# A four-layer transformer stack on one core: reordered software pipeline, other PSUM banks, and modulation loads on ScalarE's queue

### What does this kernel compute?

```
ada = silu(c) @ W_ada + b_ada            # six rows of 144 per batch: shift, scale, gate, twice
h = norm(x) * (1 + scale_msa) + shift_msa
q, k, v = split(h @ W_qkv + b_qkv)       # 16 heads of 9 channels; layers 1 and 3: q = norm(q), k = norm(k)
attn = softmax(q @ k.T / sqrt(9))
x = x + gate_msa * ((attn @ v) @ W_proj + b_proj)
h = norm(x) * (1 + scale_mlp) + shift_mlp
x = x + gate_mlp * (gelu(h @ W_fc1 + b_fc1) @ W_fc2 + b_fc2)   # 576 hidden channels
```

### Which lines change?

All engines' loops get one iteration fewer and new orders and offsets (b and p are reached one or two indices earlier), other PSUM banks with the matching `*_after` waits, and the modulation loads of the next layers move from the sync engine's queue to the end of ScalarE's iteration. The first layer's loads in `first_loads` keep their t. Cut here: the other `*_after` functions, which change as `s01_after` does, and the middle of the VectorE and GpSimd orders. `first_statistics(t + 1)` stays at the end of VectorE's iteration.

```diff
@@ -57,19 +57,19 @@
-WS_AT = (0, 3, 12, 20)
-WA_AT = 24
-HT_BANK = 2, 1
+WS_AT = (0, 2, 11, 19)
+WA_AT = 23
+HT_BANK = 6, 1
 QKV_BANK = 0, 1
-MT_BANK = 5, 6
+MT_BANK = 5, 4
 AV_BANK = 7, 4
 OB_BANK = 7, 6
-OT_BANK = 3, 6
-PJ_BANK = 2, 2
-S_BANK = (6, 2, 3, 5), (4, 7, 3, 2)
-K_BANK = (3, 2, 7, 5), (3, 4, 5, 6)
-T2_BANK, W_BANK = 6, 4
-F_BANK = 5, 6, 7
+OT_BANK = 2, 6
+PJ_BANK = 3, 3
+S_BANK = (4, 2, 5, 3), (4, 7, 3, 2)
+K_BANK = (2, 7, 6, 3), (6, 4, 2, 5)
+T2_BANK, W_BANK = 7, 5
+F_BANK = 5, 6, 5
 def build(nc, x_in, cT, wcat, wlast, masks, wproj, w2cat, aff, qkaff, ident, out):
@@ -310,8 +310,6 @@
                 if t == 0:
                     next_ws(1)
-                elif t == 3:
-                    sp.wait_ge(mod_out[1], 32 * (L - 1))
...
-            def next_mod1(p):
-                if is_pair(p) and p + PAIRS < NP:
-                    sp.wait_ge(gate_rdy, 2 * p + 2)
-                    load_mod(sp, p // PAIRS + 1, 0, p % PAIRS)
-            def next_mod2(p):
-                if is_pair(p) and p + PAIRS < NP:
-                    sp.wait_ge(gate2_rdy, p + 1)
-                    load_mod(sp, p // PAIRS + 1, 1, p % PAIRS)
             def next_weights(p):
                 if is_pair(p) and p % PAIRS == PAIRS - 1 and p // PAIRS + 2 < L:
@@ -369,18 +356,16 @@
                     sp.dma_start(out[2 * j:2 * j + 2].rearrange("b t c -> t b c"), x[:, 2 * j:2 * j + 2, :]
                                  ).then_inc(out_done, 16)
-            for t in range(NP + 11):
-                stack_rows(2 * t - 5)
-                next_mod1(t - 5)
-                maxima_rows(2 * t - 6)
-                next_mod2(t - 7)
-                stack_rows(2 * t - 4)
-                maxima_rows(2 * t - 5)
+            for t in range(NP + 10):
+                stack_rows(2 * t - 3)
+                maxima_rows(2 * t - 4)
+                stack_rows(2 * t - 2)
+                maxima_rows(2 * t - 3)
                 first_loads(t)
-                next_weights(t - 8)
+                next_weights(t - 6)
                 if t in (WS_AT[1] + 3, WS_AT[2] + 3):
                     next_ws(2 if t == WS_AT[1] + 3 else 3)
-                result(t - 8)
+                result(t - 7)
             sp.wait_ge(out_done, 16 * PAIRS)
...
             def s01_after(b):
                 if b % 2 == 0:
-                    after((oT_read, b - 3), (mT_read, b - 1), (f1_read, b // 2 - 4), (ob_read, b - 3),
-                          (T2_read, b // 2 - 4), (k3_read, b - 3), (s0_read, b - 2))
-                    after((k1_read, b - 2), (s3_read, b - 1), (pj_read, b - 4), (hT_read, b + 2),
-                          (pj_read, b - 5), (s1_read, b - 2))
-                else:
-                    after((av_read, b - 2), (k1_read, b - 2), (w_read, b // 2 - 4), (s0_read, b - 2))
-                    after((ob_read, b - 3), (av_read, b - 3), (k2_read, b - 3), (f2_read, b // 2 - 4),
+                    after((mT_read, b - 1), (s0_read, b - 1), (av_read, b - 3), (k1_read, b - 3),
+                          (s0_read, b - 2))
+                    after((k0_read, b - 2), (s3_read, b - 1), (oT_read, b - 4), (k2_read, b - 3),
+                          (s1_read, b - 2))
+                else:
...
-            for t in range(NP + 8):
-                fc2(t - 7, 1, (3, 4))
-                values(2 * t - 8, 0)
-                query_scores(2 * t - 6, 0)
-                query_scores(2 * t - 6, 1)
-                qkv_mm(2 * t - 3)
-                values(2 * t - 8, 1)
-                key_scores(2 * t - 7, 0)
-                proj(2 * t - 9)
-                ob(2 * t - 8)
-                key_scores(2 * t - 7, 1)
-                values(2 * t - 7, 0)
-                hT(2 * t - 2)
-                oT_tr(2 * t - 8)
-                h2T(t - 6)
-                mT_tr(2 * t - 6)
-                values(2 * t - 7, 1)
-                proj(2 * t - 8)
-                fc1(t - 6, 0)
-                ob(2 * t - 7)
-                fc1(t - 6, 1)
-                query_scores(2 * t - 5, 0)
-                query_scores(2 * t - 5, 1)
-                fc1(t - 6, 2)
-                fc1(t - 6, 3)
-                fc1(t - 6, 4)
-                qkv_mm(2 * t - 2)
-                fc2(t - 6, 0, (0, 1, 2))
-                key_scores(2 * t - 6, 0)
-                key_scores(2 * t - 6, 1)
-                fc2(t - 6, 0, (3, 4))
-                mT_tr(2 * t - 5)
-                hT(2 * t - 1)
-                fc2(t - 6, 1, (0, 1, 2))
-                oT_tr(2 * t - 7)
+            for t in range(NP + 7):
+                values(2 * t - 6, 0)
+                query_scores(2 * t - 4, 0)
+                query_scores(2 * t - 4, 1)
+                qkv_mm(2 * t - 1)
+                values(2 * t - 6, 1)
+                key_scores(2 * t - 5, 0)
+                key_scores(2 * t - 5, 1)
+                ob(2 * t - 6)
+                proj(2 * t - 7)
+                hT(2 * t)
+                values(2 * t - 5, 0)
+                oT_tr(2 * t - 6)
+                h2T(t - 5)
+                mT_tr(2 * t - 4)
+                values(2 * t - 5, 1)
+                proj(2 * t - 6)
+                fc1(t - 5, 0)
+                ob(2 * t - 5)
+                fc1(t - 5, 1)
+                query_scores(2 * t - 3, 0)
+                query_scores(2 * t - 3, 1)
+                fc1(t - 5, 2)
+                fc1(t - 5, 3)
+                fc1(t - 5, 4)
+                qkv_mm(2 * t)
+                fc2(t - 5, 0, (0, 1, 2))
+                key_scores(2 * t - 4, 1)
+                key_scores(2 * t - 4, 0)
+                fc2(t - 5, 0, (3, 4))
+                mT_tr(2 * t - 3)
+                hT(2 * t + 1)
+                fc2(t - 5, 1, (0, 1, 2))
+                oT_tr(2 * t - 5)
+                fc2(t - 5, 1, (3, 4))
...
-            for t in range(NP + 8):
-                copy_otA(2 * t - 9)
-                copy_hA(2 * t - 3)
-                copy_otB(2 * t - 9)
-                exps(2 * t - 8, 3)
-                second_part(2 * t - 5)
-                copy_qk(2 * t - 3)
-                squares(2 * t - 3)
-                copy_oT(2 * t - 8)
-                exps(2 * t - 7, 0)
-                exps(2 * t - 7, 1)
-                copy_v(2 * t - 4)
-                exps(2 * t - 7, 3)
-                exps(2 * t - 7, 2)
-                copy_hA(2 * t - 2)
-                copy_hB(2 * t - 2)
-                copy_otB(2 * t - 8)
-                copy_otA(2 * t - 8)
-                copy_h2B(t - 6)
-                copy_h2A(t - 6)
-                copy_mT(2 * t - 6)
-                copy_oT(2 * t - 7)
-                gelu_table(t - 6)
-                first_part(2 * t - 4)
-                gelu(t - 6, 0)
-                second_part(2 * t - 4)
-                first_part(2 * t - 3)
-                gelu(t - 6, 1)
-                copy_v(2 * t - 3)
-                gelu(t - 6, 2)
-                exp_table(t - 6)
-                copy_qk(2 * t - 2)
-                exps(2 * t - 6, 1)
-                squares(2 * t - 2)
-                copy_mT(2 * t - 5)
-                exps(2 * t - 6, 2)
+            def next_mod1(p):
+                if is_pair(p) and p + PAIRS < NP:
+                    if p == 0:
+                        act.wait_ge(mod_out[1], 32 * (L - 1))
+                    act.wait_ge(gate_rdy, 2 * p + 2)
+                    load_mod(act, p // PAIRS + 1, 0, p % PAIRS)
+            def next_mod2(p):
+                if is_pair(p) and p + PAIRS < NP:
+                    act.wait_ge(gate2_rdy, p + 1)
+                    load_mod(act, p // PAIRS + 1, 1, p % PAIRS)
+            for t in range(NP + 7):
                 copy_hB(2 * t - 1)
-                exps(2 * t - 6, 0)
+                exps(2 * t - 6, 3)
+                copy_otA(2 * t - 7)
+                copy_hA(2 * t - 1)
+                copy_otB(2 * t - 7)
+                second_part(2 * t - 3)
+                copy_qk(2 * t - 1)
+                squares(2 * t - 1)
+                copy_oT(2 * t - 6)
+                exps(2 * t - 5, 0)
+                exps(2 * t - 5, 1)
+                exps(2 * t - 5, 2)
+                copy_hA(2 * t)
+                exps(2 * t - 5, 3)
+                copy_v(2 * t - 2)
+                copy_hB(2 * t)
+                copy_otA(2 * t - 6)
+                copy_otB(2 * t - 6)
+                copy_h2A(t - 5)
+                copy_mT(2 * t - 4)
+                copy_h2B(t - 5)
+                copy_oT(2 * t - 5)
+                gelu_table(t - 5)
+                first_part(2 * t - 2)
+                copy_v(2 * t - 1)
+                gelu(t - 5, 0)
+                second_part(2 * t - 2)
+                first_part(2 * t - 1)
+                gelu(t - 5, 1)
+                gelu(t - 5, 2)
+                exp_table(t - 5)
+                copy_qk(2 * t)
+                exps(2 * t - 4, 2)
+                squares(2 * t)
+                copy_mT(2 * t - 3)
+                exps(2 * t - 4, 0)
+                exps(2 * t - 4, 1)
+                next_mod1(t - 4)
+                next_mod2(t - 7)
```

(168 more changed lines are left out.)

110 lines of the change are left out of this document (20 added, 90 removed).

### What did one profiled run look like?

One profiled execution on the slowest core, in us unless ns is written; L12 is line 12 of the kernel. 1 busy time (PEld: TensorE's weight loads), 2 busy tenths in 40 slices (PEclk: granted clock), 3 DMA queues, 4 the chain that ended last, 5 costly groups with the idle time before them and its releaser, 6 DMA issues.

```text
span 603.3 us, 19683 instructions
## 1 busy us (share of the span) xinstructions
PE 546.8 (91%) x6304; PEld 380.6 (63%) x6304; DVE 471.7 (78%) x1447; ACT 455.8 (76%) x1127; POOL 394.2 (65%) x1100
## 2 busy tenths in 40 slices
PE   6456689999999999999999999999999999999987
PEld 1123346677767766667676677777667666666765
DVE  2645556777999999999888888887989999989531
ACT  1024447878989998889788888878888988888764
POOL 3243334557677778777766655566888899997542
PEclk7855877999999999999999999999999999999999
DMA  8845487775554475384544455495344333333210
GB/s 228 278 61 128 109 180 181 171 176 145 150 114 114 131 133 131 99 209 122 126 117 110 111 131 133 133 194 137 108 122 108 97 90 81 74 72 82 49 32 30
DMA packets 162554, 75.35 MB, mean 125 GB/s; under 512 B 138634, under 2 KB 160266, under 8 KB 162454
## 3 DMA queue, kind: packets, MB, share of 16 engines
q1 hardware_dynamic: 160630, 71.92, 49.2%
q10 hardware_dynamic: 1824, 2.19, 1.2%
HBM read 38.34 MB, written 1.40 MB: 66 GB/s over the span
## 4 chain that ended last, share of the span: by engine, by line
PE 30%; DVE 27%; POOL 15%; issue 12%; DMA 9%; ACT 4%; SPq 1%; DVEq 1%; POOLq 0%; ACTq 0%
DVE mx L1247 11%; DMA qkT<-stack 6%; PE bank L768 5%; PE bank L685 5%; PE bank L631 3%; PE bank L754 3%; PE bank L645 2%; PE bank L668 2%; PE bank L721 2%; DVE stack L1239 1%; POOL x L1549 1%; POOL qy L1493 1%; PE bank L613 1%; POOL bs L1477 1%; POOL qy L1499 1%
## 5 line engine op out<-in xcount | busy, mean ns | idle before, releaser
L1247 DVE TENSOR_REDUCE mx<-bank 128x4 f32<-128x512 f32 x256 | 161.1, 680 | 16.1 <-PE bank L645 16.1
L900 ACT ACTIVATE e<-bank 128x512 f32<-128x512 f32 x256 | 146.7, 602 | 14.4 <-PE bank L668 13.6
L1508 POOL TENSOR_TENSOR stack<-rem,stack 128x144 bf16<-128x144 f32 x128 | 57.2, 458 | 73.7 <-ACT stack L886 73.7
L768 PE MATMUL bank<-w,gT 128*128 128x144 f32 (+1 forms) x640 | 103.0, 293 | 0.6 <-DVE mx L1247 0.6
L754 PE MATMUL bank<-h2A,wa 128*128 128x256 f32 x320 | 97.4, 394 | 6.5 <-DVE mx L1247 4.6
L768 PEld LDWEIGHTS bank<-w,gT 128*128 128x128 f32 (+1 forms) x640 | 86.5, 190 | 12.7 <-DVE mx L1247 8.8
L685 PE MATMUL bank<-e,v 128*32 128x128 f32 x2048 | 84.3, 283 | 4.0 <-ACT e L900 2.4
L685 PEld LDWEIGHTS bank<-e,v 128*32 128x32 f32 x2048 | 50.0, 110 | 34.4 <-issue 24.7
L631 PE MATMUL bank<-wa,hA 128*128 128x432 f32 x128 | 67.8, 614 | 3.3 <-DVE rem L1146 1.9
L754 PEld LDWEIGHTS bank<-h2A,wa 128*128 128x128 f32 x320 | 48.3, 189 | 21.9 <-DVE mx L1247 10.0
L886 ACT CAST stack<-rem 128x576 bf16<-128x576 f32 x64 | 49.0, 766 | 8.6 <-DVE rem L1146 7.0
(11 more groups left out here) (143 smaller groups left out, 1289.2 us busy)
## 6 DMA issues: line engine op xcount, KB each, us to landing
mod<-mod_scratch SPq DMA_DIRECT2D x60, 432.0 KB, 4.0
wa<-in_wcat SPq DMA_DIRECT2D x4, 576.0 KB, 5.9
qkT<-mT SPq DMA_DIRECT2D x128, 6.0 KB
mod<-in_wcat SPq DMA_DIRECT2D x4, 432.0 KB, 6.8
mod<-mod_scratch ACTq DMA_DIRECT2D x4, 432.0 KB, 6.0
ws_raw<-in_wlast SPq DMA_DIRECT2D x4, 414.6 KB
w<-in_w2cat SPq DMA_DIRECT2D x4, 360.0 KB, 6.3
out_x<-x SPq DMA_DIRECT2D x8, 144.0 KB, 1.9
```

The source lines that it names most:

```text
L768: mm = pe.matmul(bank[W_BANK][:, u * C:(u + 1) * C], gT[0:k, par, c, u * T:(u + 1) * T], w2[0:k, w, c, :], start=(c == 0), stop=(c == FC - 1))
L900: act.activation(e[:, par, g * GRP:(g + 1) * GRP, :], bank[K_BANK[par][g]][:], ACT.Exp, scale=float(D) ** -0.5).then_inc(e_rdy[g], 1)
L1247: dve.tensor_reduce(mx[:, par, g * GRP:(g + 1) * GRP], bank[S_BANK[par][g]][:].rearrange("p (h k) -> p h k", k=T), AX_X, ALU.max).then_inc ...
L1508: pool.tensor_tensor(slots[:, of, k, 0:D], heads(rem[:, par, :])[:, of, :], slots[:, of, 3, 0:D], ALU.subtract).then_inc((x3q_rdy, x3k_rdy ...
```

### How fast was the old version?

| | |
|---|---|
| median of 3 runs | 606.71 us |
| time of the profiled execution | 605.08 us |
| its span | 603.3 us |
| mean granted TensorE clock | 0.948 |
| PE, TensorE matmul | 546.8 us busy, 91% of the span |
| PEld, TensorE weight load | 380.6 us, 63% |
| DVE, VectorE | 471.7 us, 78% |
| ACT, ScalarE | 455.8 us, 76% |
| POOL, GpSimd | 394.2 us, 65% |

### Did it help?

Change in run time: +2.8%.

The changed kernel takes 623.66 us in the median of 4 runs (622.98 to 624.96) against 606.9 us for the kernel before (4 runs). The ratio is 1.0283 with a 95% interval of 1.0241 to 1.0326: slower by 2.8%, outside the forecast range. The profiled execution took 624.96 us, its span is 623.2 us, the mean granted clock 0.945. The kernel before was timed again beside each group of experiments: 607.5 us beside the first three (7 runs), 606.8 us beside the last three (13 runs, 603.3 to 609.8).

What follows compares the result with a forecast made beforehand. TensorE was taken as nearly always occupied from 150 us, so a new order could only win idle time. The sum was 606.7 - 4.3 (start) - 3 (orders) + 1.5 (loads) = 600.9 us; predicted 601 us, range 589 to 613.

Steps and rivals of the forecast that it cites:

- the moved loads: ScalarE, 24 iterations: 48 loads at 0.49 us issue time, 23.5 us in all, mostly fitting its slack; 1.5 us exposed.
- the new start and orders: TensorE: 4.3 us gained in the fill and about 3 us of idle time in layers 1 and 3.
- VectorE waited only 0.3 us for the modulation rows: VectorE: its wait for these rows before was only 0.3 us, so loading them sooner wins nothing.
- The start gains 4.3 us: Fill: half of TensorE's 8.6 us wait for the transposed stack goes, as first loads stand one iteration later relative to work.
- The rebalanced orders win 3 us: Layers 1 and 3: the rebalanced orders win about 3 us of idle time.
- No full iteration is saved: Whole pipeline: batch 0's modulation to the pair's last addition spans about seven iterations before and after.
- The strongest way to the other side: Layers 0 to 2: over half of 23.5 us delays exponentials and TensorE, start's gain lost, about 618 us; slower by over 1%: 0.18.

Runs made afterwards that it cites:

- the first three: Changed kernel, loads back on sync queue: 614.76 us; old kernel, loads on ScalarE's queue: 625.52 us; changed kernel, ScalarE's loads beside even batch's rows: 624.23 us.
- the last three: Changed kernel: ScalarE's loads apart, 621.78 us; both on sync beside odd rows, 626.31 us; on sync, first-layer loads earlier and copy_v later, 613.17 us.

### Why was the prediction wrong?

The main cause of the loss is where the modulation loads (`mod<-mod_scratch`, broadcasts of 432 KB) now fall in time. Two of them go out back to back, the first within 0.2 us and the second within 0.6 us of the maxima rows of the odd batch (`qkT<-mT`, 6 KB each), for which TensorE's key scores wait. In layers 1 and 2 the rows then land 5.0 us behind the copy that feeds them instead of 2.7 us, and the 1.7 us by which they had been early are gone; TensorE's wait for them grew from 0.5 to 10.8 us. With only the loads put back on the sync queue, spread around the even rows, the changed kernel took 614.8 instead of 623.7 us; with only the loads moved, the old kernel took 625.5 instead of 607.5 us; and with both loads on the sync queue but at the harmful moment the changed kernel took 626.3 us. The last shows that beside the odd rows the moment is enough, without a second queue.

It does not show that the queue never matters. With ScalarE issuing the two loads of an iteration apart, away from the odd rows, the rows landed in 2.7 us and layers 1 and 2 were within 1.1 us of their length with the loads on the sync queue, but the kernel took 621.8 us. The difference stood in layer 0, where a load from ScalarE went out while the sync engine was still issuing a transpose of the stack; that transpose took 14.8 us to land instead of 8.0 us.

The Trainium skill, "DMA: Bandwidth & Descriptors", section "Issuing engines are not separate DMA queues", says that transfers started by different engines run on the same 16 DMA engines and interleave, and that another issuing engine saves only issue time. The runs with the burst beside the rows agree: 623.7 us from ScalarE's queue and 626.3 us from the sync engine's. Spread, the two engines gave 621.8 and 614.8 us, at moments that were not quite the same.

Two steps of the prediction failed, each a term of its sum. It put the moved loads at +1.5 us and the new start and orders at -7.3 us. With the loads on the sync queue the start, orders and banks measured +7.3 us, and the loads on top of that +8.9 us. With the loads' term alone corrected the prediction's sum would be 608.3 us, inside its range, and with the other alone 615.5 us, above it; it took both errors to come out 22.8 us too low.

Point by point:

- *The loads' cost is their issue time on ScalarE, 0.98 us an iteration, of which 1.5 us in all is exposed.* This step failed by what it left out: it priced the move by the issuing engine alone and never asked what would be in flight beside the loads. The part that it did count was right: worked out from the trace, the 48 issues took 23.9 us (23.5 predicted), and ScalarE stood for 2.3 us in all for nothing but issuing, as its sequencer issued most loads behind running exponentials. It is not so cheap everywhere: with the loads ahead of the GELU's table load, that table load waited 13.0 us in all against 0.6 us.
- *VectorE waited only 0.3 us for the modulation rows, so loading them sooner wins nothing.* Right; the wait is 0.3 us after too.
- *The start gains 4.3 us, half of TensorE's 8.6 us wait for the transposed stack, because the first layer's loads stand one iteration later.* The size agrees, 4.9 us up to pair 0's MLP transposes, but by luck. The stack wait was moved, not won: it fell from 7.6 to 4.6 us up to that point and rose from 1.5 to 5.0 us in layer 0, 10.3 us in all against 9.4 us. From pair 1's MLP transposes to pair 2's the changed kernel takes 20.7 us, the old one 16.8 us. With the loads on the sync queue, the first layer's loads put one iteration earlier again and one copy moved, the start stayed at 95.7 us and this stretch fell from 20.1 to 16.9 us. That fits the later loads running into transposes that TensorE was about to need, but it rests on one profiled execution each; the medians, 614.8 and 613.2 us, do not differ clearly. What shortened the start stays open.
- *The rebalanced orders win 3 us of idle time in layers 1 and 3.* Wrong in sign. With the loads back on the sync queue, layer 1 is still 2.1 us and the last stage 4.2 us longer than before, and the median of that kernel is 7.3 us above that of the kernel before. TensorE waits there 9.6 us in all for maxima ahead of the key scores (1.4 us before) and 5.5 us for the GELU ahead of fc2, which was not among its waits before. Moving one copy behind the GELU raised the latter to 8.3 us. What in the orders or banks causes these waits stays open.
- *No full iteration is saved.* This held: an iteration takes some 16 us, the start won 4.9 us.
- *The strongest way to the other side: over half of the issue time delays the exponentials, 618 us.* The side was right and 623.7 us is not far, but the mechanism was another: the exponentials came later as they waited for key scores (23.4 us in all against 13.6 us before), and the key scores for the maxima rows.

A smaller part of the loss goes with TensorE's clock. From 200 to 300 us the granted clock was 0.97 against 1.00 before, which by the two windows is 2 x 50 x 0.03 = 3 us at full rate. The trace after has four short stretches at the lower level (1.2 of 2.4 GHz) between 100 and 600 us, near 119, 231, 269 and 573 us; the one before has none there. Two of them, near 119 and 269 us, came at the end of long DMA waits on the chain (8.6 us for the stack from 109 us, 5.8 us for the rows from 264 us). With the loads on the sync queue two such stretches stayed, near 119 and 229 us; with the first layer's loads earlier as well there was none, in an execution that was one of the fastest of ten. That the waits cause the drops was not tested by itself.

The two parts do not add up. The loads cost 18.0 us in the old order and 8.9 us in the new one; the new orders cost 7.3 us with the loads on the sync queue and nothing clear with the loads on ScalarE's (625.5 us in the old order, 623.7 us in the new one); together they cost 16.8 us (16.2 us against the 607.5 us that the smaller steps go by). A likely reason, not shown, is that where one wait already holds TensorE, the other is partly hidden behind it.

### What carries over to other kernels?

Before moving a bulk load to another queue, look up which small transfers are in flight at the new moment and how early they are: here 1.7 us of slack stood against a delay of 2.3 us. A DMA at the end of an engine's order need not be issued at the end of its work: here ScalarE's sequencer issued the loads while the exponentials ahead of them in the order were still running. And where nothing waits for a load (0.3 us here), bringing it sooner wins nothing, so the move has to pay in another way.

### What did the runs show of the hardware?

- Two broadcasts of 432 KB beside transfers of 6 KB lengthened the small ones, from their issue to landing, from 2.7 to 5.0 us from the other queue and to 3.9 to 4.0 us from their own, where their issue came 0.9 us later as well.
- One load issued 0.1 us ahead of the odd rows left them at 3.1 us from copy to landing in the median; two took them to 5.0 us. One load issued 0.6 us ahead of the even rows and one 0.04 us behind them, both on the sync queue, left the even rows at 2.7 to 2.9 us in the median of each layer, with single cases of 4.3 us and above.
- A DMA transpose of the stack that landed in 3.7 us undisturbed took 8.0 us behind six loads on its own queue, and 14.8 us where ScalarE issued a load during its issue as well.
- A load's issue on ScalarE's sequencer, 0.37 us in the median, left ScalarE idle for 2.3 us in all over 48 loads while exponentials were queued, and for 11.2 us, some 0.5 us an iteration, where it stood ahead of a table load.
